# A fused attention and gated-FFN layer: the SiLU and the exponentials go to PSUM, and GpSimd's copy of the exponentials goes

### What is the reference?

```
xn = (x - mean(x)) / sqrt(var(x) + 1e-5)              # x: [2048, 512]
q, k, v = split(xn @ Wqkv + bqkv)                     # 128 columns each
s = softmax(q @ k.T / sqrt(128)) @ v @ Wo + bo
ffn = (silu(xn @ Wg.T) * (xn @ Wu.T)) @ Wd.T          # inner 1792, int4 weights, a scale per group of 128
out = x + s * silu(ffn)
```

### What was edited?

ScalarE writes the 16-bit high part of the exponentials itself, straight from the scores, and then writes the exponentials in 32 bits over the scores in PSUM, by a second activation; `p32` and GpSimd's copy are gone. VectorE subtracts the high part from what is in PSUM, and a score bank is free once VectorE has done so. The SiLU goes to PSUM bank 5 from step 1 on (step 0 keeps `silu32` in SBUF), so the ring of the FFN products has five banks. Tile 3 leaves `POOL_ADDS`: VectorE drains its last gate and up parts, where ScalarE drained and GpSimd added them.

```diff
--- before.py
+++ after.py
@@ -69,7 +69,7 @@
 H_RING = 3
 Y_RING = 4
 G_RING = 3
-F_RING = 6
+F_RING = 5
 WARM = 80
 
 
@@ -110,7 +110,7 @@
 APART_Y = (9, 10, 11, 12)
 FIRST_Y = 4
 EARLY = FIRST_Y * HT
-POOL_ADDS = 6
+POOL_ADDS = (0, 1, 2, 4, 5)
 AHEAD = EARLY + HT
 MAIN = 2
 
@@ -120,13 +120,18 @@
     kind, tile, at = item
     if kind == "y":
         return tile == OT - 1 or (tile in APART_Y and at < 2)
-    return 0 < at < (HT - 1 if tile < POOL_ADDS else HT)
+    return 0 < at < (HT - 1 if tile in POOL_ADDS else HT)
 
 
 def added_by_pool(item):
 
     kind, tile, at = item
-    return kind != "y" and tile < POOL_ADDS and at == HT - 1
+    return kind != "y" and tile in POOL_ADDS and at == HT - 1
+
+
+def both_added(tile):
+
+    return 2 * POOL_ADDS.index(tile) + 2
 
 
 DVE_ITEMS = [i for i in FFN_ITEMS if drained_by_vector(i)]
@@ -198,7 +203,6 @@
         max_col = sb("max_col", [P, QT], F32)
         max_less = sb("max_less", [P, QT], F32)
         neg_max = sb("neg_max", [P, OWN], F16)
-        p32 = sb("p32", [P, P_RING, 2, OWN], F32)
         p16 = sb("p16", [P, P_RING, 2, 2, OWN], F16)
         inv_sum = sb("inv_sum", [P, QT], F32)
         o_norm = sb("o_norm", [P, QT, D], F32)
@@ -218,7 +222,7 @@
         k_ps, v_ps, max_ps, q_ps = bank[2], bank[3], bank[4:6], bank[6]
         score_ps, o_ps, tail_ps = bank[0:S_RING], bank[6], bank[7]
         turned_ps, spread_ps = bank[5][:, 0:P], bank[5][:, P:P + 4]
-        ffn_ps = (bank[3], bank[4], bank[0], bank[1], bank[2], bank[5])
+        ffn_ps, silu_ps = (bank[3], bank[4], bank[0], bank[1], bank[2]), bank[5]
 
         names = """weights_landed wo_landed scales_landed residual_landed gate_landed up_landed gate_rest_landed up_rest_landed
             down_landed out_stored ident_zeroed ident_ready ones_ready v_ones_ready consts_ready absmax_ready absmax_turned row_max_ready row_diag_ready absmax_spread wo_absmax_ready wo_absmax_turned wo_max_ready wo_absmax_spread fit_ready wo_fit_ready w_scaled w_hi_ready wk_ready wqv_ready
@@ -250,6 +254,14 @@
             if pair < AHEAD:
                 held = bank[7] if pair % 2 == 0 else bank[6] if pair < EARLY else bank[5]
             return held[:, half * OWN:(half + 1) * OWN]
+
+        def silu_of(u):
+
+            return silu_ps.rearrange("p (b r) -> p b r", r=OWN) if u else silu32[:]
+
+        def scores_of(kp):
+
+            return score_ps[kp % S_RING].rearrange("p (k q) -> p k q", q=OWN)
 
         def xT_at(t):
 
@@ -411,15 +423,8 @@
             add_gate_up(2)
             for kp in range(KP):
 
-                pool.wait_ge(s["exp_done"], kp + 1)
-                if kp >= P_RING:
-                    pool.wait_ge(s["pv_product"], kp - P_RING + 1)
-                nc.gpsimd.tensor_scalar(p16[:, kp % P_RING, 0], p32[:, kp % P_RING], 1.0, 0.0,
-                                        ALU.mult, ALU.add).then_inc(s["p_hi_ready"], 1)
                 if kp == 2:
                     h_lo(0)
-                if kp == 4:
-                    add_gate_up(3)
 
 
             add_y(0)
@@ -506,8 +511,8 @@
                 if kind == "y":
                     if tile >= Y_RING:
                         act.wait_ge(s["y_added"], tile - Y_RING + 1)
-                    if tile < POOL_ADDS:
-                        act.wait_ge(s["gu_added"], 2 * (tile + 1))
+                    if tile in POOL_ADDS:
+                        act.wait_ge(s["gu_added"], both_added(tile))
                     dst, scale = y_part[:, tile % Y_RING, at, :], down_dq[:, at, tile:tile + 1]
                 elif added_by_pool(item):
                     if tile >= Y_RING:
@@ -525,13 +530,17 @@
 
             def silu(u):
 
-                if 2 * u < POOL_ADDS:
-                    act.wait_ge(s["gu_added"], 2 * (2 * u + 2))
+                if 2 * u in POOL_ADDS:
+                    act.wait_ge(s["gu_added"], both_added(2 * u))
+                if 2 * u + 1 in POOL_ADDS:
+                    act.wait_ge(s["gu_added"], both_added(2 * u + 1))
                 else:
                     act.wait_ge(*drained(("g", 2 * u + 1, HT - 1)))
                 if u:
                     act.wait_ge(s["h_ready"], u)
-                nc.scalar.activation(silu32[:], g32[:, u % G_RING], ACT.Silu).then_inc(s["silu_done"], 1)
+                if u == 1:
+                    act.wait_ge(*drained(early(AHEAD - 1)[1]))
+                nc.scalar.activation(silu_of(u), g32[:, u % G_RING], ACT.Silu).then_inc(s["silu_done"], 1)
 
             def h_hi(u):
                 act.wait_ge(s["h_ready"], u + 1)
@@ -592,13 +601,11 @@
             for kp in range(KP):
                 act.wait_ge(s["score_product"], kp + 1)
                 if kp >= P_RING:
-
-                    act.wait_ge(s["p_lo_ready"], kp - P_RING + 1)
-                scores = score_ps[kp % S_RING].rearrange("p (k q) -> p k q", q=OWN)
-                nc.scalar.activation(p32[:, kp % P_RING], scores, ACT.Exp, scale=exp_scale[:, 0:1]
+                    act.wait_ge(s["pv_product"], kp - P_RING + 1)
+                nc.scalar.activation(p16[:, kp % P_RING, 0], scores_of(kp), ACT.Exp, scale=exp_scale[:, 0:1]
+                                     ).then_inc(s["p_hi_ready"], 1)
+                nc.scalar.activation(scores_of(kp), scores_of(kp), ACT.Exp, scale=exp_scale[:, 0:1]
                                      ).then_inc(s["exp_done"], 1)
-                if kp == 2:
-                    drain_early(15)
                 if kp >= KP - 3:
                     drain_early(EARLY + kp - (KP - 3))
                 if kp == 5:
@@ -626,7 +633,7 @@
             def last_silu(b):
                 act.wait_ge(*drained(("g", 2 * u_last + b, HT - 1)))
                 act.wait_ge(s["h_ready"], u_last)
-                nc.scalar.activation(silu32[:, b], g32[:, u_last % G_RING, b], ACT.Silu
+                nc.scalar.activation(silu_of(u_last)[:, b], g32[:, u_last % G_RING, b], ACT.Silu
                                      ).then_inc(s["silu_done"], 1)
 
             def last_h_hi(b):
@@ -760,13 +767,15 @@
             def make_h(u):
                 dve.wait_ge(s["silu_done"], u + 1)
 
-                if 2 * u < POOL_ADDS:
-                    dve.wait_ge(s["gu_added"], 2 * (2 * u + 2))
+                if 2 * u in POOL_ADDS:
+                    dve.wait_ge(s["gu_added"], both_added(2 * u))
+                if 2 * u + 1 in POOL_ADDS:
+                    dve.wait_ge(s["gu_added"], both_added(2 * u + 1))
                 else:
                     dve.wait_ge(*drained(("u", 2 * u + 1, HT - 1)))
                 if u >= 2:
                     dve.wait_ge(s["h_lo_ready"], u - 1)
-                nc.vector.tensor_tensor(h32[:, u % 2], silu32[:], u32[:, u % G_RING], ALU.mult
+                nc.vector.tensor_tensor(h32[:, u % 2], silu_of(u), u32[:, u % G_RING], ALU.mult
                                         ).then_inc(s["h_ready"], 1)
 
             def accumulate_early(pair):
@@ -885,10 +894,11 @@
             make_h(0)
             split_v(4)
             for kp in range(KP):
-                if kp < 2:
+                if kp < 3:
                     accumulate_early(13 + kp)
                 dve.wait_ge(s["p_hi_ready"], kp + 1)
-                nc.vector.tensor_tensor(p16[:, kp % P_RING, 1], p32[:, kp % P_RING],
+                dve.wait_ge(s["exp_done"], kp + 1)
+                nc.vector.tensor_tensor(p16[:, kp % P_RING, 1], scores_of(kp),
                                         p16[:, kp % P_RING, 0], ALU.subtract
                                         ).then_inc(s["p_lo_ready"], 1)
                 if kp == 0:
@@ -929,7 +939,7 @@
                 dve.wait_ge(s["silu_done"], u_last + b + 1)
                 dve.wait_ge(*drained(("u", 2 * u_last + b, HT - 1)))
                 dve.wait_ge(s["h_lo_ready"], u_last - 1)
-                nc.vector.tensor_tensor(h32[:, u_last % 2, b], silu32[:, b], u32[:, u_last % G_RING, b],
+                nc.vector.tensor_tensor(h32[:, u_last % 2, b], silu_of(u_last)[:, b], u32[:, u_last % G_RING, b],
                                         ALU.mult).then_inc(s["h_ready"], 1)
 
             def last_h_lo(b):
@@ -1085,13 +1095,11 @@
                         pe.wait_ge(s["wo_fit_ready"], 1)
                     elif pair < AHEAD:
                         wait_for_pair(pair - 2)
-                    elif pair == AHEAD + F_RING - 1:
-                        wait_for_pair(AHEAD - 1)
                     elif pair < AHEAD + F_RING:
                         if pair == AHEAD:
                             pe.wait_ge(s["gate_rest_landed"], 16)
                             pe.wait_ge(s["up_rest_landed"], 16)
-                        pe.wait_ge(s["exp_done"], KP - S_RING + 1 + pair - AHEAD)
+                        pe.wait_ge(s["p_lo_ready"], KP - S_RING + 1 + pair - AHEAD)
                     else:
                         wait_for_pair(pair - F_RING)
                 if kind == "y":
@@ -1177,7 +1185,7 @@
                 if kp == 4:
                     pe.wait_ge(s["max_reduced"], QT * NG)
```

(2 more changed lines are left out.)

### What does the profiler show before the change?

One profiled execution on the slowest core, in us unless ns is written; L12 is line 12 of the kernel. 1 busy time (PEld: TensorE's weight loads), 2 busy tenths in 40 slices (PEclk: granted clock), 3 DMA queues, 4 the chain that ended last, 5 costly groups with the idle time before them and its releaser, 6 DMA issues. The chain is left out here.

```text
span 126.8 us, 2768 instructions; the slowest of 8 cores (124.1 to 126.8 us)
## 1 busy us (share of the span) xinstructions
PE 98.5 (78%) x964; PEld 81.1 (64%) x964; DVE 99.8 (79%) x219; ACT 78.9 (62%) x164; POOL 81.2 (64%) x90
## 2 busy tenths in 40 slices
PE   6921995779899999999799998889959597734600
PEld 6911883658398598589589797678838476522300
DVE  0037693999898685598579789988899999999772
ACT  4002343849377477369995777979969596747720
POOL 6006389779929225070489979955959698688490
PEclk9997579999999999999999999999999999998595
DMA  1999999999999999950000000000000000000004
GB/s 54 186 283 288 342 272 210 239 217 183 165 167 166 178 193 162 193 109 9 0 0 5 0 0 0 0 5 3 0 0 5 0 3 0 0 0 0 5 3 165
DMA packets 6302, 12.07 MB, mean 95 GB/s; under 512 B 272, under 2 KB 2960, under 8 KB 6160
## 3 DMA queue, kind: packets, MB, share of 16 engines
q0 software_dynamic: 2256, 5.51, 27.1%
q1 hardware_dynamic: 3088, 5.24, 14.5%
q10 hardware_dynamic: 944, 1.14, 3.3%
HBM read 16.87 MB, written 0.52 MB: 137 GB/s over the span
## 5 line engine op out<-in xcount | busy, mean ns | idle before, releaser
L370 POOL TENSOR_TENSOR ysum<-ysum,y_part 128x1024 f32<-128x1024 f32 (+1 forms) x13 | 26.9, 2073 | 3.6 <-ACT y_part L523 2.7
L1111 PE MATMUL bank<-xnT,gate 128*128 128x256 f16 x112 | 21.4, 272 | 5.5 <-DVE u L757 4.6
L757 DVE SCALAR_TENSOR_TENSOR g<-bank,gate_dq,g 128x256 f32<-128x256 f32 x36 | 17.2, 477 | 5.5 <-PE bank L1111 3.6
L1111 PE MATMUL bank<-xnT,up 128*128 128x256 f16 x112 | 21.4, 272 | 0.0
L1111 PE MATMUL bank<-h,down 128*128 128x256 f16 x112 | 17.2, 288 | 4.5 <-DVE u L757 2.0
L523 ACT ACTIVATE y_part<-bank,down_dq 128x256 f32<-128x256 f32 x44 | 18.0, 479 | 3.4 <-PE bank L1111 3.4
L757 DVE SCALAR_TENSOR_TENSOR u<-bank,up_dq,u 128x256 f32<-128x256 f32 x36 | 17.0, 473 | 0.0
L681 DVE BATCH_NORM_STATS2 bn<-x_rows 128x6 f32<-128x512 f32 x16 | 10.1, 679 | 8.3 <-DMA x_rows<-x 8.3
L1111 PEld LDWEIGHTS bank<-h,down 128*128 128x128 f16 x112 | 11.0, 102 | 7.9 <-DVE u L757 2.9
L1111 PEld LDWEIGHTS bank<-xnT,gate 128*128 128x128 f16 x112 | 10.1, 98 | 8.7 <-DVE u L757 5.9
L1017 PE MATMUL bank<-xnT,wqkv 128*128 128x256 f16 (+1 forms) x72 | 12.7, 326 | 2.6 <-POOL wqkv L326 1.7
(11 more groups left out here) (122 smaller groups left out, 211.6 us busy)
## 6 DMA issues: line engine op xcount, KB each, us to landing
x_rows<-x SPq DMA_DIRECT2D x3, 1024.0 KB, 18.7
down<-down_q POOLq DMA_DIRECT2D x1, 1792.0 KB, 39.7
gate<-gate_q POOLq DMA_DIRECT2D x1, 1280.0 KB, 23.8
up<-up_q POOLq DMA_DIRECT2D x1, 1280.0 KB, 30.0
x_rows<-x SPq DMA_DIRECT2D x2, 512.0 KB, 9.3
wqkv<-wqkv ACTq DMA_DIRECT2D x1, 768.0 KB, 10.1
x_res<-xT SPq DMA_DIRECT2D x1, 512.0 KB, 28.2
gate<-gate_q POOLq DMA_DIRECT2D x1, 512.0 KB, 13.0
```

The source lines that it names most:

```text
L370: nc.gpsimd.tensor_tensor(ysum[:, js[0]:], ysum[:, js[0]:], y_part[:, tile % Y_RING, js[0]:], ALU.add).then_inc(s["y_added"], 1)
L757: nc.vector.scalar_tensor_tensor(dst, ffn_out(item), scale, dst, ALU.mult, ALU.add).then_inc(s["dve_drained"], 1)
L1111: last = nc.tensor.matmul(ffn_out(item), w, moving, start=(part == 0), stop=(part == 1))
```

### What were the times without the change?

| | before |
|---|---|
| device time, median of 3 (lowest to highest) | 128.54 us (128.33 to 129.05) |
| the profiled execution: its own time, span of its slowest core | 128.6 us, 126.8 us |
| TensorE busy | 98.5 us, 78% of the span |
| VectorE busy | 99.8 us, 79% |
| ScalarE busy | 78.9 us, 62% |
| GpSimd busy | 81.2 us, 64% |
| spans of the cores | 124.1 to 126.8 us |

### Did it help?

Faster: a run takes 3.3% less time than it did.

The changed kernel takes 124.31 us (124.07 to 124.94) where the kernel before takes 128.65 (128.33 to 129.05). The ratio is 0.9669, 95% interval 0.9622 to 0.9715: 3.3% faster. The forecast was 123.5 us, in a range of 121.0 to 126.5.

The account below looks back on a forecast made before the run. VectorE was taken to bound the late FFN, busy 23.7 of 24 us. A ceiling of 7.0 - 0.8 + 0.5 = 6.7 us, less 1.5 to 2 handed back, gave about 5 us saved: 123.5 us, range 121.0 to 126.5.

Parts of the forecast that it names:

- The bound: Late FFN, 92 to 116 us: VectorE bounds it, busy 23.7 of 24 us, the other engines at 18.8 or less.
- the SiLU term: Late FFN: six products from 1580 to about 684 ns, two halves from 1292 to about 477, 7.0 us less VectorE work.
- Why the products were slow: VectorE's plain tensor operations are slow when both inputs lie in SBUF: 1580 ns, against 684 with first input in PSUM.
- Attention: VectorE saves 4.3 us, ScalarE takes near 5 us more exponentials; the stage ends 0 to 1 us earlier.
- the +0.5 us of the sum: Attention's gain as counted in the sum, for a stage expected to end 0 to 1 us earlier.
- near 5: Attention: ScalarE's eight added exponentials of up to 0.7 us each, near 5 us of work in all.
- What was handed back: Late FFN: GpSimd's work and a ring one bank shorter should together hand back 1.5 to 2 us of the saving.
- The sum: Whole kernel: 7.0 - 0.8 + 0.5 = 6.7 us as ceiling, less 1.5 to 2 us, about 5 us saved.
- Attention with the drains moved to VectorE: Attention's 0.5 us gain in the sum, against 0.8 us for two drains that VectorE takes from ScalarE.
- the attention term: The sum's part for attention: +0.5 us for the stage ending earlier, with -0.8 us for VectorE's two added drains.

### Why was the prediction right, and what it had wrong?

**The main cause.** The kernel got faster because VectorE's SiLU products no longer wait for GpSimd. With only the SiLU moved to PSUM the kernel took 123.40 us, ratio 0.957 (0.954 to 0.961), more than the whole gain of 3.3%. With only the exponentials moved it took 129.97 us, ratio 1.008 (1.006 to 1.011). The two halves together are the change: 0.967.

**The bound, right, but part of it was waiting.** The prediction had VectorE as the bound of the late FFN, busy 23.7 of 24 us, with the slow SiLU products on its path. It was, but 1.7 us of each step of 7.25 us were spent held by GpSimd. The step fell to 6.00 us, and the product in it from 2.37 to 0.68.

**The size of the SiLU term, right for the work.** It forecast 7.0 us less VectorE work. The products took 9.5 + 2.6 = 12.1 us before, and take 3.4 + 0.7 + 0.8 = 4.9 now: 7.2. It did not count that the hold goes on for other instructions with two SBUF inputs: VectorE's low parts of the last step went from 552 to 847 ns each, its last two multiplications from 423 to 832, together 1.4 us back.

**Why the products were slow, wrong.** The prediction took a VectorE operation to be slow because both of its inputs lie in SBUF, and read the mean of 1580 ns as what each product takes. In the kernel before, a product with both inputs in SBUF took 0.69 us while GpSimd was idle, and others up to 2.37 us: they waited for the GpSimd instruction under way. With GpSimd's 2.4 us sums cut into pieces of 0.8 us, and both inputs still in SBUF, the products fell from 1580 to 877 ns on average. That alone won nothing (ratio 1.005), and the likely reason is that the pieces cost GpSimd 6.8 us more in all; the PSUM input removes the wait at no such price.

**Attention, wrong in sign.** The step that failed is "I expect this stage to end 0 to 1 us earlier", the +0.5 us of the sum. VectorE's 4.2 us of saved work were there as forecast, but they were off the path: VectorE only waited longer, 4.6 us for ScalarE where it had waited 1.7 for GpSimd. The price of the added exponentials was right: ScalarE was busy 9.75 us with its exponentials where it had been 5.34, 4.4 more where "near 5" was said. What went wrong is the path: the prediction set VectorE's saving against this work, and only ScalarE's work lay on the path. ScalarE has 18.3 of 20 us busy between 58 and 78 us (16.8 before), the weighted values end 0.85 us later and the next SiLU begins 2.4 us later. With only the exponentials moved, the kernel took 1.1 us more than the kernel before (1.0083 x 128.9), where 0.5 us was forecast as a gain.

Two more parts of the edit were in that. The last gate and up parts of FFN tile 3, which the change gave to VectorE, are not the reason: with ScalarE draining them again the kernel took 124.85 us, ratio 0.966, as the changed kernel. And 0.34 us of the lateness was there before attention began, since ScalarE's first SiLU now waits for GpSimd ahead of its table load. How much of the 1.1 us that is was not tried.

**What was handed back, near in size, and wrong in one of its two reasons.** The prediction took 1.5 to 2 us off for GpSimd's work and for the shorter ring. In a late step the product is 1.69 us shorter and the step 1.25 us, so 0.44 us of each is handed back. GpSimd is no bound: with half of its sums left out, the step stayed at 6.00 us and the kernel at 124.39. The ring has a part: with four banks in place of five the step took 6.40 us and the kernel 126.23, ratio 0.978. That five banks already hold the step at 6.00 us is likely and not shown. What six banks would give with the SiLU in PSUM could not be tried, all eight banks being in use.

**The sum.** The SiLU term less what was to be handed back came to 7.0 - 1.75 = 5.25 us; with the SiLU alone moved the kernel took 5.5 us less (128.9 to 123.4). That these are so near is partly luck, since the hold on the other instructions (about 1.1 us in that kernel) was no term of the sum. Attention with the drains moved to VectorE came to 0.5 - 0.8 = -0.3 us; it measured -1.2 on top of the SiLU's gain (0.9669 less 0.9572, of 128.7 us). So about 5 us were forecast, and 4.3 came out (128.65 to 124.31); what is missing is the attention term.

### What carries over to other kernels?

An instruction of VectorE with two SBUF inputs that is far longer in some places than in others, and ends soon after a GpSimd instruction does, is likely waiting and not computing; see which GpSimd instruction was under way when it began, and give it a PSUM input before changing its work. A change that takes work from an engine off the path and gives it to the engine on it can lose, however large the saving: of two edits made together here, one gave 4.3% and the other cost about 1%. And the busiest engine of a stretch after a change need not bind it: take away part of its work before believing so.

### What did the runs show of the hardware?

- VectorE's 128x512 product with two SBUF inputs took 0.68 to 0.69 us with no GpSimd instruction beside it and up to 2.37 us with one, and the wait is counted as busy time. With one input in PSUM it took 0.68 to 0.69 us every time beside the same GpSimd work.
- A GpSimd sum over 1024 columns took 2.38 us; in four instructions of 256 columns it took 4 x 0.77 us, about 0.7 us more.
- With GpSimd's sums in such pieces, TensorE stood for 1.98 us, up to 84.33 us. Between 85 and 87 us its granted clock was 0.50, the lower of its levels (1.2 GHz), and pairs of matmuls came every 0.43 us; from 88 us on it was 1.00 again and they came every 0.22 us.
- ScalarE's SiLU over 512 columns took 637 ns into SBUF and 611 ns into PSUM, its exponentials 704 and 696. The Trainium skill ("ScalarE: Activation LUTs", Step-by-step: what each stage is for) has ScalarE faster to PSUM than to SBUF; the sign agrees, and the gain is 1 to 4%.
